# First expert run split into two groups of two batches

**Trace summary.** How to read it: one execution, slowest core, us unless ns; L and a number is a source line. 1 busy time by engine, 2 the same in 40 slices (tenths; PEclk the granted TensorE clock), 3 DMA queues, 4 the chain that set the end, 5 groups by cost and what they waited for, 6 DMA issues and landing times.

```text
span 1418.8 us, 23917 instructions
## 1 busy us (share of the span) xinstructions
PE 1017.2 (72%) x9138; PEld 539.4 (38%) x9139; DVE 1071.3 (76%) x1568; ACT 1107.0 (78%) x552; POOL 1074.3 (76%) x327
## 2 busy tenths in 40 slices
PE   5069636666778868777886878788687778657865
PEld 5069621112233324223332422333233234446865
DVE  6346596779878897987889798788979788633735
ACT  3046349999999999989999998999999997323432
POOL 2744329999899899889989988997899894442362
PEclk7579868999999899999999989999999999678987
DMA  8122350001360442136044213504330354565133
GB/s 287 51 60 65 99 208 1 0 0 61 74 159 7 120 108 72 61 75 147 18 120 103 77 61 72 139 30 120 80 100 12 109 135 145 174 124 142 43 101 103
DMA packets 98391, 129.81 MB, mean 91 GB/s; under 512 B 8937, under 2 KB 77714, under 8 KB 97266
## 3 DMA queue, kind: packets, MB, share of 16 engines
q1 hardware_dynamic: 92338, 117.99, 30.4%
q0 software_dynamic: 4800, 9.87, 2.1%
q10 hardware_dynamic: 1152, 0.53, 0.2%
HBM read 72.05 MB, written 56.31 MB: 90 GB/s over the span
## 4 chain that ended last, share of the span: by engine, by line
POOL 47%; PE 15%; ACT 15%; issue 12%; DVE 7%; DMA 4%; DVEq 0%; SPq 0%; POOLq 0%; ACTq 0%
POOL A L577 43%; ACT A L653 7%; ACT A L659 7%; PE ACC L1248 5%; PE CT L1239 5%; POOL sorted_tokens L551 4%; DMA A<-sorted_tokens 1%; DVE A L986 1%; DMA expert_outputs<-A 1%; PE ACC L1290 1%; PE CT L1214 1%; PE MX L1360 1%; DVE X L957 1%; DVE A L786 1%; DVE RD L1056 1%
## 5 line engine op out<-in xcount | busy, mean ns | idle before, releaser
L577 POOL TENSOR_TENSOR A<-DPAD 128x4092 f32<-128x4092 f32 (+5 forms) x96 | 692.0, 7229 | 68.2 <-PE ACC L1290 68.0
L986 DVE SCALAR_TENSOR_TENSOR A<-SPAD,PCOL,CT 128x1022 f32<-128x1022 f32 (+15 forms) x504 | 596.9, 1246 | 49.1 <-PE ACC L1290 48.8
L1290 PE MATMUL ACC<-A,WSEL 128*32 128x512 f32 (+15 forms) x4032 | 500.8, 613 | 182.4 <-ACT A L653 151.1
L653 ACT ACTIVATE A<-A,BDMG 128x3072 f32<-128x3072 f32 (+15 forms) x128 | 456.5, 3566 | 9.3 <-POOL A L577 8.6
L659 ACT ACTIVATE A<-A 128x3072 f32<-128x3072 f32 (+15 forms) x128 | 444.5, 3473 | 21.6 <-DVE A L986 21.6
L1290 PEld LDWEIGHTS ACC<-A,WSEL 128*32 128x32 f32 x4032 | 113.7, 111 | 458.9 <-issue 216.4
L577 POOL TENSOR_TENSOR A<-DPAD,DNOW 128x3072 f32<-128x3072 f32 (+3 forms) x32 | 218.5, 6827 | 43.5 <-DVE DPAD L970 36.0
L560 POOL DMA_INDIRECT expert_outputs<-A x86 | 84.4, 981 | 140.0 <-DVE A L950 134.1
L626 ACT ACTIVATE A<-A 128x512 f32<-128x512 f32 x86 | 54.2, 630 | 110.8 <-DVE A L938 104.6
L551 POOL DMA_INDIRECT sorted_tokens<-LT,A x64 | 62.4, 974 | 44.4 <-issue 29.5
L938 DVE TENSOR_TENSOR A<-CT,COLS 128x512 f32<-128x512 f32 x86 | 59.2, 688 | 36.8 <-PE CT L1239 35.7
(11 more groups left out here) (188 smaller groups left out, 1193.5 us busy)
## 6 DMA issues: line engine op xcount, KB each, us to landing
R<-band SPq DMA_DIRECT2D x32, 1024.0 KB, 7.1
exponentials<-LT SPq DMA_DIRECT2D x8, 2080.0 KB, 6.3
R<-exponentials SPq DMA_DIRECT2D x8, 2048.0 KB, 12.5
band<-R SPq DMA_DIRECT2D x120, 128.0 KB, 4.4
sorted_tokens<-R SPq DMA_DIRECT2D x2, 3096.0 KB, 11.4
A<-sorted_tokens SPq DMA_DIRECT2D x78, 64.5 KB, 1.9
LT<-expert_outputs SPq DMA_DIRECT2D x8, 512.0 KB, 5.5
band<-V SPq DMA_DIRECT2D x1, 4096.0 KB, 20.0
```

The costliest lines, as they stand in the source:

```text
L577: pool.tensor_tensor(DQ[m % 2][:, 0:n, lo:T], one, other, ALU.subtract).then_inc(diff_d, 1)
L653: act.activation(quad, quad, ACT.Gelu, bias=BDMG[:, :], scale=-1.0 if negated(m) else 1.0).then_inc(gelu_d, 1)
L986: last = dve.scalar_tensor_tensor(BQ[m % 2][:, i, lo:T], SPAD[:, PAD - back:PAD - back + T - lo], PCOL[:, HORIZON - 1 - j:HORIZON - j], SP ...
L1290: last = pe.matmul(sums[32 * q:32 * q + 32, cols], WSEL[:, kind, k, :], src, start=(k == 0), stop=(k == 3), tile_position=(0, 32 * q), ski ...
```

**Starting point.**

- time before, median of 3: 1425.38 us (1424.87 to 1433.41)
- profiled execution, time / span: 1420.63 / 1418.8 us
- busy PE, DVE, ACT, POOL: 72%, 76%, 78%, 76%
- chain that ended last, by engine: POOL 47%, PE 15%, ACT 15%, issue 12%, DVE 7%
- routing of 32 tiles on DVE until the places are known: 24.81 to 37.35 us
- 32 scatters of tokens on POOL: 38.36 to 79.02 us
- outputs of the 40 tiles, first and last issue on POOL: 88.92 and 166.07 us
- first difference of the attention on POOL: 203.00 us

**Reference program.**

```python
def _L0_ffn_ref(x, rms_w, gate_w, W1, b1, W2, b2):
    ...
    xn = x * jax.lax.rsqrt(ms + EPS) * rms_w
    logits = jnp.einsum('btd,ed->bte', xn, gate_w)
    scores = jax.nn.softmax(logits, axis=-1)
    top1_idx = jnp.argmax(scores, axis=-1)
    top1_score = jnp.max(scores, axis=-1)
    out = jnp.zeros_like(xn)
    for e in range(E):
        h = jax.nn.silu(jnp.einsum('btd,df->btf', xn, W1[e]) + b1[e])
        ye = jnp.einsum('btf,fd->btd', h, W2[e]) + b2[e]
        out = jnp.where((top1_idx == e)[..., None], ye, out)
    return out * top1_score[..., None]
...
x = x + 0.5 * _L0_ffn_ref(_layernorm(x, axis=-1), ...)
x = x + _L0_attn_ref(_layernorm(x, axis=-1), ...)
x = x + 0.5 * _L0_ffn_ref(_layernorm(x, axis=-1), ...)
```

**Modification.** The first run is routed in two groups, batches 0 and 1 (16 tiles, 23 sorted tiles) and batches 2 and 3 (the same), so 46 sorted tiles instead of 40. On VectorE the order is route(0), the attention constants, route(1); TensorE, ScalarE and VectorE wait for the expert numbers of both groups before the first slot. On GpSimd LEAD is 16, so that all 16 scatters of the second group stand ahead of the first output. SyncE loads sorted tiles once the first group is scattered. TensorE's part of the constants moves into slots 1 and 3. The outputs of batches 0 and 1 are loaded once the first 23 tiles are stored; their additions, moments, roots and norm are done in slots 31 to 43. Slots 25 to 46 are written out instead of looped. In the second expert run only group numbers and counts are renamed.

```diff
+    HALF = TILES // 2
+    FIRST = (0, HALF, 0, EARLY)
+    COUNT = (HALF, HALF, EARLY, TB)
+    SORTED = (TILES + 2 * (E - 1), TILES + 2 * (E - 1))
+    ROWS0 = (0, HALF + E - 1, 0, EARLY + E - 1)
     SORTED_ROWS = (TILES + 2 * E) * P
-    LOOPS = SORTED[0] // UNROLL - 1
...
-            for i in (0, None, LOOPS):
+            for i in (0, None, *range(KNOWN // UNROLL, (SORTED[0] + UNROLL - 1) // UNROLL)):
                 held = {}
                 if i is None:
-                    with engine.Fori(1, LOOPS) as i:
+                    with engine.Fori(1, KNOWN // UNROLL) as i:
                         for c in range(1, UNROLL + 1):
                             slot(i, c, held)
                 else:
...
         def inside(ph, i, c):
             return not isinstance(i, int) or 0 <= UNROLL * i + c < SORTED[ph]
+        def stored(ph, k):
+            return ph * ((SORTED[0] + 3 - k) // 4)
...
             def sorted_tiles():
-                sp.wait_ge(scattered, 16 * TILES)
-                for c in range(UNROLL):
-                    load_tile(sp, 0, 0, c)
-                with sp.Fori(0, LOOPS) as i:
-                    for c in range(UNROLL):
-                        sp.wait_ge(y_stored[c % 4], 16 * (2 * i + c // 4 + 1))
-                        load_tile(sp, 0, i + 1, c)
+                sp.wait_ge(scattered[0], 16 * COUNT[0])
+                for n in range(SORTED[0]):
+                    if n == ROWS0[1]:
+                        sp.wait_ge(scattered[1], 16 * COUNT[1])
+                    if n >= UNROLL:
+                        sp.wait_ge(y_stored[n % 4], 16 * ((n - UNROLL) // 4 + 1))
+                    load_tile(sp, 0, n // UNROLL, n % UNROLL)
+                    if n == ROWS0[1] + UNROLL:
+                        for k in range(4):
+                            sp.wait_ge(y_stored[k], 16 * ((ROWS0[1] + 3 - k) // 4))
+                        for b in range(B // 2):
+                            load_outputs(0, b)
                 for k in range(4):
-                    sp.wait_ge(y_stored[k], 16 * (SORTED[0] // 4))
-                for b in range(B):
+                    sp.wait_ge(y_stored[k], 16 * stored(1, k))
+                for b in range(B // 2, B):
                     load_outputs(0, b)
             sorted_tiles()
...
-            def scatter(g):
-                scale(2 * ((g + 1) // 2), range(B) if g == 0 else range(B - 1) if g == 1 else (B - 1,))
-                if g < 2:
+            def scatter_ready(g):
+                if g != 1:
+                    scale(2 * (g // 2), range(B) if g == 0 else range(B - 1) if g == 2 else (B - 1,))
+                if g in (0, 2):
                     pool.iota(UID[:, :, D:D + 1].bitcast(i32), [[P, TILES]], base=0, channel_multiplier=1
                               ).then_inc(numbered, 1)
-                    pool.wait_ge(numbered, g + 1)
-                    pool.wait_ge(xs_cleared, 16 * (g + 1))
+                    pool.wait_ge(numbered, g // 2 + 1)
+                    pool.wait_ge(xs_cleared, 16 * (g // 2 + 1))
                 pool.wait_ge(route_ready, g + 1)
-                pool.wait_ge(act_scaled, (B, B + len(NORMS[1]) + B - 1, B + len(NORMS[1]) + B - 1)[g])
-                pool.wait_ge(pool_scaled, (B, 2 * B - 1, 2 * B)[g])
-                for n in range(FIRST[g], FIRST[g] + COUNT[g]):
+                pool.wait_ge(act_scaled, (B // 2, B, B + len(NORMS[1]) + B - 1, B + len(NORMS[1]) + B - 1)[g])
+                pool.wait_ge(pool_scaled, (B, B, 2 * B - 1, 2 * B)[g])
+            def scatter(g, first, last):
+                for n in range(FIRST[g] + first, FIRST[g] + last):
                     pool.indirect_dma_start(
                         out=xs_d, out_offset=bass.IndirectOffsetOnAxis(POS[:, n:n + 1], 0),
-                        in_=UID[:, n, :], in_offset=None).then_inc(scattered, 16)
+                        in_=UID[:, n, :], in_offset=None).then_inc(scattered[g], 16)
             def outputs(ph, first, last):
...
                     pool.indirect_dma_start(
                         out=ys_d, out_offset=bass.IndirectOffsetOnAxis(XS[t % UNROLL][:, D:D + 1].bitcast(u32), 0),
                         in_=YB[t % 4], in_offset=None).then_inc(y_stored[t % 4], 16)
-            scatter(0)
-            outputs(0, 0, SORTED[0])
+            scatter_ready(0)
+            scatter(0, 0, COUNT[0])
+            scatter_ready(1)
+            scatter(1, 0, LEAD)
+            for t in range(SORTED[0]):
+                outputs(0, t, t + 1)
+                if LEAD + t < COUNT[1]:
+                    scatter(1, LEAD + t, LEAD + t + 1)
...
             gate_exponentials(0)
-            act.wait_ge(eid_ready, 1)
-            act.wait_ge(weights_ready, 6)
+            gate_exponentials(1)
+            act.wait_ge(eid_ready, 2)
             act.wait_ge(ffn_loaded, 16 * (E + 2))
-            slots(act, lambda i, c, held: expert(0, i, c, held))
+            def slot(i, c, held):
+                expert(0, i, c, held)
+                if isinstance(i, int) and UNROLL * i + c == APPLY_AT:
+                    for g in (0, 1):
+                        act.wait_ge(scattered[g], 16 * COUNT[g])
+                    apply_norm(1, 0)
+            slots(act, slot)
...
             for batches in NORMS[1]:
-                apply_norm(1, batches[0])
+                if batches[0]:
+                    apply_norm(1, batches[0])
                 for b in batches:
...
+            def weights_turned():
                 dve.wait_ge(pe_const, 2)
-                dve.tensor_copy(RELT, MX[0][0:BD, 0:HORIZON]).then_inc(weights_ready, 1)
+                dve.tensor_copy(RELT, ACC[0][0:BD, 0:HORIZON]).then_inc(weights_ready, 1)
                 dve.wait_ge(pe_const, 3)
-                dve.tensor_copy(WDT.rearrange("p h c -> p (h c)"), MX[1][:, 0:HALVES * P]).then_inc(weights_ready, 1)
+                dve.tensor_copy(WDT.rearrange("p h c -> p (h c)"), ACC[0][:, BANK:BANK + HALVES * P]
+                                ).then_inc(weights_ready, 1)
+            def weights_made():
                 dve.wait_ge(pe_const, 4)
-                dve.tensor_copy(PCOL[:, :], MX[0][:, 0:HORIZON]).then_inc(weights_ready, 1)
+                dve.tensor_copy(PCOL[:, :], ACC[0][:, 0:HORIZON]).then_inc(weights_ready, 1)
                 dve.wait_ge(pe_const, 5)
-                dve.tensor_copy(F[:, :, :, :].rearrange("p h k c -> p (h k c)"), MX[1][:, :]).then_inc(weights_ready, 1)
+                dve.tensor_copy(F[:, :, :, :].rearrange("p h k c -> p (h k c)"), ACC[0][:, BANK:2 * BANK]
+                                ).then_inc(weights_ready, 1)
...
+            def apply(g):
+                b = NORMS[1][g][1]
+                dve.wait_ge(norm_biased, norm_group(1, g))
+                for n in range(b * TB, (b + 1) * TB):
+                    last = dve.tensor_scalar(U[:, n, :], X[:, n, :], ROOT[:, n:n + 1], BIAS[:, n:n + 1],
+                                             ALU.mult, ALU.add)
+                last.then_inc(dve_scaled, 1)
...
             route(0)
             attention_constants()
+            route(1)
             dve.wait_ge(ffn_loaded, 16 * (E + 2))
-            slots(dve, lambda i, c, held: expert(0, i, c, held))
-            for g, batches in enumerate(NORMS[1]):
-                for b in batches:
-                    add_outputs(0, b * TB, (b + 1) * TB)
+            def slot(i, c, held):
+                expert(0, i, c, held)
+                if not isinstance(i, int):
+                    return
+                t = UNROLL * i + c
+                if t == 1:
+                    weights_turned()
+                if t == 3:
+                    weights_made()
+                if t >= MADE:
+                    add_outputs(0, min(HALF, 3 * (t - MADE)), min(HALF, 3 * (t - MADE) + 3))
+                if t in MOMENTS_AT:
+                    b = MOMENTS_AT.index(t)
                     dve.wait_ge(ffn_added, b + 1)
                     moments(1, b)
-                roots(1, g, False)
-                b = batches[1]
-                dve.wait_ge(norm_biased, norm_group(1, g))
-                for n in range(b * TB, (b + 1) * TB):
-                    last = dve.tensor_scalar(U[:, n, :], X[:, n, :], ROOT[:, n:n + 1], BIAS[:, n:n + 1],
-                                             ALU.mult, ALU.add)
-                last.then_inc(dve_scaled, 1)
+                if t == ROOTS_AT:
+                    roots(1, 0, False)
+                if t == APPLY_AT:
+                    for g in (0, 1):
+                        dve.wait_ge(scattered[g], 16 * COUNT[g])
+                    apply(0)
+            slots(dve, slot)
+            for b in NORMS[1][1]:
+                add_outputs(0, b * TB, (b + 1) * TB)
+                dve.wait_ge(ffn_added, b + 1)
+                moments(1, b)
+            roots(1, 1, False)
+            apply(1)
...
-            def attention_constants():
+            def weights_turned():
                 pe.wait_ge(consts_ready, 1)
```

(136 more changed lines are left out.)

**Outcome.** Change in run time: +0.42%.

The changed kernel takes 1433.96 us in the median of 20 runs (1429.8 to 1436.2), the kernel before 1427.16 us beside it (20 runs, 1421.98 to 1433.41). The ratio is 1.0042, 95% interval 1.0031 to 1.0053: slower by 0.42%, some 6 us, within 1% and clear of noise. The profiled execution took 1431.82 us with a span of 1429.9 us.

The account below looks back on a forecast made before the run. GpSimd's 32 scatters were taken to bound this stage before the change. Terms 22.4 - 14.0 = +8.4 us, plus about 1 us for TensorE's clock, gave 1434.8 us, range 1427 to 1443.

Parts of the forecast that it names:

- +22.4 us until the last expert output: Expert stage: the last output goes at about 188.5 us instead of 166.07, 22.4 us later than before.
- -14.0 us behind it: Behind the last expert output: VectorE's additions, moments, roots and norm of batches 0 and 1 are gone, saving 14.0 us.
- about +1 us for TensorE's clock: TensorE: its clock falls during the stall, adding about 1 us to the +8.4 us sum.
- the second routing stands behind constants that wait for their last weights: VectorE: attention constants wait for weights landing at 57.72 and end at about 67.2 us; the second routing follows.
- the second places at 76.5 us: VectorE: second routing, half as many columns, estimated at 9.3 us after the constants, gives its places at 76.5 us.
- the first output at 97.8: GpSimd: the second group's 16 scatters run from 77.4 to 97.8 us, with outputs standing behind them.
- 5.8 us from the first output to tile 6: Start of outputs: only four output buffers, VectorE stops at the fifth tile until about 100, tile 6 leaves at about 103.6.
- 39 tiles at 1.98 us: Expert slots after tile 6: 39 more tiles at 1.98 us each bring tile 45 to 180.8 us.
- some 7 us for additions, moments, roots and norm inside the slots: Slots: about 14 us of VectorE work for batches 0 and 1, about half hidden in idle time, some 7 us on the path.
- The forecast's strongest way to no loss: Batches' work hides fully in slots and the buffer stall costs only GpSimd's queue: about 1424 us; no separate chance given.

**Why the prediction was right, and by which terms.**

It forecast 1434.8 us, slower by 9.4 us and within 1%, by +22.4 us until the last expert output, -14.0 us behind it and about +1 us for TensorE's clock. The kernel took 1433.96 us, ratio 1.0042 (about +6). Direction and terms held. That the time came out within 1 us is partly luck: the forecast added its 9.4 us to 1425.38, and the kernel before took 1427.16 in the longer series.

**The main cause.** The split was to let the experts start earlier. They do, by about 6 us (the first output was written at 82.83 us, where the kernel before scattered its first at 88.92), but the second group's places come late, and its 16 scatters then hold GpSimd until 94.9 us while finished outputs wait. The four output buffers fill, VectorE waits 5.73 us, and tile 8 can't be loaded until output 0 is stored, so TensorE is idle 5.44 us and restarts at a lower clock. With only six scatters ahead of the outputs and the rest by turns, and nothing else changed, the kernel took 1424.28 us at a ratio of 0.9997 to the kernel before, and the attention's first difference came at 203.97 us instead of 211.34 (203.00 before the change). The place of the scatters is thus worth 7.4 of the stage's 8.3 us (up to 0.6 of it because the second scatters also began sooner); without it the change breaks even.

**The balance of the stage.** In the kernel before, tile 6 left at this row:

```profile
100.39 0.97 POOL L560 DMA_INDIRECT expert_outputs<-A  x1 [0.96 <-DVE A L950]
```

Tile 6 now leaves at 103.52, 3.1 us later. From there the old kernel took 65.7 us for 33 tiles; the new one needs 77.25 us for its 39, measured with the work in the slots put back behind them, so the six new tiles cost 11.6 us. The work in the slots adds 7.6, and 14.0 are saved behind the last output: 3.1 + 11.6 + 7.6 - 14.0 = 8.3 us.

**Why the scatters come late.** The forecast said that the second routing stands behind constants that wait for their last weights. They began at 57.03 us after a wait of 25.49 us, and the routing ran from 65.70 to 74.56. With that routing alone put ahead of the constants, the kernel took 1415.81 us (ratio 0.9934), with the first difference at 195.33 us: 16 us that the split could have brought and that this order gave away. There, all scatters ahead of the outputs cost about 1 us at most, as they fill time in which no output is ready. The weights themselves are late because SyncE issues 61 small loads one after another from 28.16 to about 55 us (the chain of waits before 57 us is this issuing); no run here tried them in another order or on another queue.

**The start was right by two errors.** The forecast had the second places at 76.5 us and the first output at 97.8; it was 74.6 and 95.2, 2.6 us sooner. The weights landed 0.7 us sooner, the constants took 8.7 us instead of 9.5 (no scatters ran beside them now, see the last section), a routing of 128 columns 8.9 instead of 9.3, and the first scatter followed the places 0.6 us sooner. The forecast had 5.8 us from the first output to tile 6, counting the output buffers alone; it was 8.3 us, because tile 6's second product stands on TensorE behind the turning of tile 8, whose load waited for output 0 (95.21 + 2.24 + 1.82, at TensorE by 99.33). So tile 6 left at 103.52 us against 103.6 forecast. That the ring of eight loaded tiles also closes was missing from the argument.

**The tiles and the work in the slots.** From tile 6 to the last output the forecast had 84.9 us and the trace has 188.41 - 103.52 = 84.9. Its terms were 39 tiles at 1.98 us, 77.2, and some 7 us for additions, moments, roots and norm inside the slots; they add up to 187.8 us for the last output where it wrote 188.5, so 0.7 us stood in no term. With that work put back behind the slots, the 39 tiles took 77.25 us, and the work in the slots thus 7.6 us (8.3 when counted over the last 14 tiles alone). The time did not move (1431.19 us, ratio 1.0038): what leaves the slots runs in part while the last two batches are loaded.

**Behind the last output** 14.0 us less were forecast, and 36.93 - 22.93 = 14.0 were measured.

**What was too much.** The extra 1 us for TensorE's clock. The clock did fall: behind the idle 5.44 us the granted clock, as a share of full speed, was 0.80 from 97 to 100 us and 0.72 from 100 to 104, where it was 1.00 in the kernel with six scatters ahead, and the next first product took 1.92 us instead of 1.06. But that lies inside the 8.3 us from the first output to tile 6, and the two errors at the start had already made up for it. The stage measured +8.3 us, where the forecast without that term had +8.4. The ratio gives about +6, with an interval of 4.4 to 7.6. The rest isn't explained: behind the first difference the two profiled executions differ the other way, by 2.8 us (1429.9 - 211.34 against 1418.8 - 203.00), in instructions that the change left as they were, and the kernel before spreads over 11 us from run to run.

**The other side.** The forecast's strongest way to no loss was that the work in the slots hides fully and the stall costs only the queue, at 1424 us. The first half is refuted by the 7.6 to 8.3 us, the second by TensorE's idle 5.44 us. The kernel that did reach 1424.28 us got there by another way, without the stall.

**What to carry to other kernels.**

In this kernel, splitting a stage to start its consumer early paid only when everything the consumer waits for, on every engine, was early: look for the engine whose program order puts the second half behind an unrelated DMA (here 25.49 us of waiting for weights). In an in-order queue that serves both intake and outputs, a block of intake ahead of the first outputs cost about 1 us at most while no output was ready, and stopped the pipeline when it was longer than the output buffers lasted; taken by turns the same instructions only built a backlog that buffers hid. To price such a queue, follow the buffers and what each gates (here the four outputs and the eight loaded tiles). The queue's rate alone misled in both kernels with the scatters by turns: it put the gain at 3.4 us where about 6.4 were measured, and it gave a loss of 5 us where none was.

**What was not expected of the hardware.**

Small VectorE instructions ran longer while GpSimd's scatters were going on. These are the same instructions on the same 128x32 operands, first in the kernel with the second routing first (scatters until 71 us), with the scatters that ran beside them, then in the one with also six scatters ahead (scatters over at 58 us):

```profile
61.85 0.41 DVE L794 TENSOR_SCALAR WSEL<-COL,ITF 128x32 f32<-128x32 f32 x1
...
63.12 0.41 DVE L794 TENSOR_SCALAR WSEL<-COL,ITF 128x32 f32<-128x32 f32 x1
```

```profile
61.30 0.97 POOL L566 DMA_INDIRECT sorted_tokens<-LT,A  x1 [0.30 <-issue]
62.58 0.97 POOL L566 DMA_INDIRECT sorted_tokens<-LT,A  x1 [0.30 <-issue]
```

```profile
62.02 0.24 DVE L794 TENSOR_SCALAR WSEL<-COL,ITF 128x32 f32<-128x32 f32 x1
...
63.12 0.24 DVE L794 TENSOR_SCALAR WSEL<-COL,ITF 128x32 f32<-128x32 f32 x1
```

Only some of them are stretched, by up to 0.17 us each, and these two end with the scatter beside them (62.26 with 62.27, 63.53 with 63.55). Over the constants it makes 0.9 us (56.72 to 66.30 against 56.67 to 65.40). The kernel before, whose scatters ran beside its constants, has the same 0.41 us every 1.27 us and took 9.5 us for them; the changed kernel took 8.7. The Trainium skill, page "GPSIMD Engine Reference", section "Key points", says that GpSimd shares its SBUF interfaces with VectorE and contends with VectorE instructions in a 2-port mode or with two SBUF inputs. By that rule such a stretch is possible, and the 0.41 us instead of 0.24 agree so far; which mode these instructions ran in no run here shows.

The landing of an output scatter took 2.24 us from its start, for 128 rows of 512 bytes. The Trainium skill, page "DMA: Bandwidth & Descriptors", section "Anatomy of one DMA — SWDGE (gpsimd) path" (a DMA issued from GpSimd), has a fit of about 2.0 us plus the bytes over 436 kB per us. An estimate from that page for 65,536 bytes is 2.15 us; the trace agrees within 0.1 us.
